# One stored mask instead of two in a four-layer graph-attention kernel: transposes of the negative mask, 0/1 tiles made on ScalarE, and the first adjacency rows cast during the operand stage

## The chip, the core and the metric

The kernel runs on one core of one Trainium2 chip. The metric is the device time of one execution in microseconds. All stages run one after another, with a barrier between them, so the time is the sum of the stages and a stage can be costed by itself. TensorE (PE) multiplies, VectorE (DVE) and ScalarE (ACT) work on tiles in SBUF and PSUM, and the sync engine (SP) issues nearly all DMAs, in program order, into one queue that the 16 DMA engines of the core serve.

## What is computed

`x` is 8192x128, `adj` is 8192x8192 of int32 zeros and ones (256 MB; about 0.8% ones, symmetric, with the diagonal). Four layers follow each other, each of the form `x = layernorm(x + layer(x, adj))`:

```
h = (x @ W.T).reshape(n, 4, 32)                       # layer 0: four heads
e = leaky_relu(h.a_src[:, None] + h.a_dst[None, :]);  e = where(adj == 0, -inf, e)
out0 = softmax(e, axis=1) @ h                         # per head

out1[i] = max over j with adj[i, j] of x[j]           # layer 1

e = leaky_relu(s_i + s_j.T) + where(adj > 0, 0, -1e9)
out2 = softmax(e) @ x                                 # layer 2

h = x @ W3; valid = (adj > 0) & (h.sum(1) != 0)       # layer 3
att = softmax(where(valid, leaky_relu(...), -1e9)), 0 outside valid
L = valid.sum(1); attention = where(att >= 1e-4, att, 0) * L, 0 where the row's top is <= 1e-4
out3 = elu(h + attention @ h)
```

## The kernel before

N = 8192 is cut into T = 64 tiles of P = 128 rows. The stages are `operands0`, `read_and_sum0`, `finish0`, `parts1`, `maxima1`, `finish1`, `attend` (layer 2), `finish2`, `attend` (layer 3, called with a threshold and therefore "gated") and `finish3`. Each is a `phase`: a block of five instruction streams with semaphores of its own, and a barrier behind it.

**The adjacency.** It is read once, in 256 pieces of 128 rows by 2048 columns (`part_of`). Each piece is loaded as int32 (`raw`, 1024 KB) and cast twice by ScalarE. `cast_one` gives a bf16 mask of 0 and 1, stored to the DRAM tensor `maskn` (512 KB a piece). `cast_neg` gives a bf16 mask that is 0 at an edge and NEG = -2^100 elsewhere, stored to `negn` (512 KB). Later stages that want the mask transposed (columns of the graph on the partitions) read `maskn` with transposing DMAs: `read_and_sum0` (L376), `maxima1` (L718) and the gated `attend` (`column_mask`). The two `attend` stages read rows of `negn` (`row_mask`).

**operands0** loads x, turns each of its 64 tiles on PE (L136), copies the turned tile out on ScalarE (L149), multiplies it with the weights (L141) and copies the product to `h` on DVE (L155). Then DVE builds the right-hand sides of layer 0 in four quarters (L281 to L291). Each quarter is 3168 KB, is written to `rhs0` by SP (L209), and its buffer `r3` is used again for the next quarter only when that write has landed.

**read_and_sum0** has an opening and eight chunks. In the opening, 36 pieces (`FIRST`: 32 that the first chunk needs, and 4 ahead) are loaded, cast twice and stored twice; no transposing DMA is issued before the last of them. A chunk is 1024 rows of the output (`CW`), and in it 64 steps run over the column tiles. A step takes one transposed mask tile of 128x1024 and one tile of right-hand sides (`rhs`, 214 KB), both kept in four buffers. DVE makes three masked comparisons (L435) and one product with the tile that ScalarE makes by a steep sigmoid (`side`, L484 and L440), and PE does 128 matmuls (L462, L466, L471). PE's counter `m1_used` gives buffers free: SP waits on it before the transpose and the right-hand side of three steps ahead, and ScalarE and DVE wait on it for the step before last. Every second step of chunks 0 to 6 also takes one more piece along: SP issues the load of a piece three ahead, then the two stores of the present piece. Thus 32 pieces go with each of chunks 0 to 5 and 28 with chunk 6, and chunk 7 has none. Once in a chunk, at its ninth step, SP also loads the 2048 KB of row scores of the next chunk (`scores`, L383), and at a chunk's end ScalarE stores 1584 KB of sums.

**maxima1** counts neighbours with matmuls of a prefix matrix on the turned mask (L746), and ScalarE copies the counts to `order` (L807). DVE compares them with a rank (L820), and PE and DVE walk through the neighbours (L755, L829). The gated **attend** multiplies turned mask tiles with a validity column on PE (L1222), so that the sum over a row is the number L of valid neighbours; **finish3** adds up those columns (L1344).

## Time and profile before

| | us |
|---|---|
| median of 3 runs | 11429.62 (11420.22 to 11430.43) |
| profiled execution, device time | 11455.58 |
| its span in the trace | 11453.8 |
| operands0 | 0 to 177 |
| read_and_sum0, opening | 177 to 382 |
| read_and_sum0, chunks 0 to 7 | 382 to 3176 |
| finish0, parts1 | 3176 to 3440 |
| maxima1 | 3440 to 7615 |
| finish1 | 7615 to 7780 |
| attend, layer 2 | 7780 to 9225 |
| finish2 | 9225 to 9430 |
| attend, layer 3 | 9430 to 11290 |
| finish3 | 11290 to 11454 |

Over the whole span PE is busy 83% of the time, DVE 84%, ACT 44%. Such shares mix stages with different limits. "DMA share" is the mean busy share of the 16 DMA engines; it can read a little over 1 where packets overlap. An idle time in the views has a releaser, which is the work whose end let the waiting instruction start.

### The profile page before, as it was taken

The numbers are of one execution on the slowest core, as the hardware profiler recorded it, in microseconds if no ns is written. First come the engines' busy times: TensorE is split into PE (matmuls) and PEld (weight loads), VectorE is DVE, ScalarE is ACT, GpSimd is POOL, SyncE is SP. The second block draws the span as 40 slices with busy tenths as digits, with TensorE's granted clock in tenths as the row PEclk, the third lists the DMA queues.
The fourth block names the chain that finished last, engine by engine and source line by source line (L and its number), as shares of the span: only waits on it lengthen the run. The fifth ranks groups of instructions, "written<-read, shape, count | busy, mean of one in ns | idle before, by whom it ended". The sixth has DMA issues, their size and how long they took to land. (4 is left out here: it accounts for less than half of the span.)

```text
span 11453.8 us, 303826 instructions
## 1 busy us (share of the span) xinstructions
PE 9458.8 (83%) x112534; PEld 7072.6 (62%) x112904; DVE 9619.2 (84%) x10885; ACT 5038.3 (44%) x4193; POOL 3.2 (0%) x6
## 2 busy tenths in 40 slices
PE   1588888888908999999999999956999937888884
PEld 0588888888903444444444444426999927888883
DVE  3577777777968888888888888878999959999996
ACT  3555555554201111111111111107999928888883
POOL 0000000000000000000000000000000000000000
PEclk6899999999959999999999999978999969999997
DMA  6999999999432111111111111113333327777774
GB/s 214 320 288 283 284 286 286 286 284 262 107 124 63 33 32 34 34 33 33 33 34 33 34 34 33 34 56 133 101 100 100 101 101 147 152 153 153 152 153 116
DMA packets 1984010, 1498.81 MB, mean 131 GB/s; under 512 B 1675042, under 2 KB 1808674, under 8 KB 1948452
## 3 DMA queue, kind: packets, MB, share of 16 engines
q1 hardware_dynamic: 1956644, 1467.15, 50.5%
q10 hardware_dynamic: 26752, 23.54, 0.7%
q8 instruction: 378, 6.19, 0.2%
q14 instruction: 236, 1.93, 0.1%
HBM read 747.97 MB, written 338.69 MB: 95 GB/s over the span
## 5 line engine op out<-in xcount | busy, mean ns | idle before, releaser
L755 PE MATMUL p_rowv<-p_hot,p_parts 128*128 x16568 | 3789.5, 380 | 151.1 <-issue 72.9
L755 PEld LDWEIGHTS p_rowv<-p_hot,p_parts 128*128 128x128 bf16 x16920 | 1602.4, 98 | 2277.1 <-issue 494.2
L829 DVE TENSOR_TENSOR p_best<-p_rowv,p_best x2050 | 2509.2, 1224 | 313.3 <-PE p_rowv L755 238.2
L435 DVE SCALAR_TENSOR_TENSOR p_s_m<-p_s_negs,p_s_d,p_s_mask 128x1024 bf16<-128x1024 f32 x1536 | 1881.6, 1281 | 756.6 <-DMA p_s_mask<-maskn 642.8
L807 ACT CAST p_order<-p_count 128x512 bf16<-128x512 f32 x1032 | 579.6, 588 | 3684.9 <-PE p_count L746 3533.5
L471 PE MATMUL p_s_acc<-p_s_rhs,p_s_m 128*128 128x66 bf16 x49152 | 2164.4, 193 | 22.1 <-issue 22.1
L1208 PE MATMUL p_acc<-p_vals,p_wT 128*128 128x128 f32 x16384 | 2040.0, 279 | 0.0
L1208 PEld LDWEIGHTS p_acc<-p_vals,p_wT 128*128 128x128 f32 x16384 | 1950.4, 195 | 0.7
L471 PEld LDWEIGHTS p_s_acc<-p_s_rhs,p_s_m 128*128 128x128 bf16 x49152 | 1892.1, 97 | 24.2 <-issue 24.2
L820 DVE TENSOR_SCALAR p_hot<-p_order,p_turn 128x1024 bf16 x2820 | 1316.4, 481 | 215.6 <-issue 185.6
L466 PE MATMUL p_s_acc<-p_s_rhs,p_s_mask 128*128 128x132 bf16 x12288 | 1413.8, 223 | 0.0
L462 PE MATMUL p_s_acc<-p_s_rhs,p_s_mask 128*128 128x64 bf16 x4096 | 789.2, 193 | 530.8 <-DVE p_s_m L440 526.6
L1193 PE MATMUL p_pT<-p_ident,p_v 128*128 128x128 f32 x8192 | 1103.2, 279 | 136.7 <-DVE p_v L1100 72.6
L1085 DVE CUSTOM_DVE_ANT_0 p_v<-p_dall,p_neg 128x2048 f32<-128x2048 f32 x512 | 1171.2, 2288 | 21.4 <-DMA p_neg<-negn 21.1
L1094 DVE SCALAR_TENSOR_TENSOR p_v<-p_v,p_low 128x2048 f32<-128x2048 f32 x512 | 1171.1, 2287 | 13.4 <-ACT p_v L1150 13.4
L484 ACT ACTIVATE p_s_side<-p_s_negs,p_s_steep 128x1024 bf16<-128x1024 f32 x512 | 588.9, 1150 | 1308.5 <-PE p_s_acc L471 1303.5
L1147 ACT ACTIVATE p_low<-p_v,p_off 128x2048 f32<-128x2048 f32 x512 | 1028.5, 2009 | 80.7 <-DVE p_off L1069 68.3
L1150 ACT ACTIVATE p_v<-p_v,p_off 128x2048 f32<-128x2048 f32 x512 | 1027.7, 2007 | 16.7
L1157 ACT COPY p_wT<-p_pT 128x1024 f32<-128x1024 f32 x896 | 886.6, 1007 | 284.2 <-PE p_acc L1208 249.5
L1193 PEld LDWEIGHTS p_pT<-p_ident,p_v 128*128 128x128 f32 x8192 | 917.3, 143 | 148.0 <-issue 146.1
L466 PEld LDWEIGHTS p_s_acc<-p_s_rhs,p_s_mask 128*128 128x128 bf16 x12288 | 767.0, 97 | 3.1 <-issue 3.1
L462 PEld LDWEIGHTS p_s_acc<-p_s_rhs,p_s_mask 128*128 128x128 bf16 x4096 | 401.6, 98 | 555.8 <-DVE p_s_m L440 550.8
(203 smaller groups left out, 4155.4 us busy)
## 6 DMA issues: line engine op xcount, KB each, us to landing
p_s_raw<-in_adj SPq DMA_DIRECT2D x256, 1024.0 KB, 6.6
p_neg<-negn SPq DMA_DIRECT2D x512, 512.0 KB, 4.1
maskn<-p_s_one SPq DMA_DIRECT2D x256, 512.0 KB, 8.5
negn<-p_s_neg SPq DMA_DIRECT2D x256, 512.0 KB, 9.4
p_s_rhs<-rhs SPq DMA_DIRECT2D x512, 214.0 KB, 3.5
p_s_negs<-rows SPq DMA_DIRECT2D x8, 2048.0 KB, 16.4
rhs<-p_o_r SPq DMA_DIRECT2D x4, 3168.0 KB, 10.4
sums<-p_s_st ACTq DMA_DIRECT2D x8, 1584.0 KB, 16.8
```

What stands on the lines that cost most here:

```text
L435: nc.vector.scalar_tensor_tensor(m1[:, k % 2, hd], negs[:, ch % 2, hd], hd_cols[:, bass.ds(i * STEPS + k, 1), hd:hd + 1].rearrange("p a c ...
L462: nc.tensor.matmul(acc[:, t, U0W:U0W + T], mask[:, k, tile], rhs[:, k, RW:], start=False, stop=False, skip_group_check=True)
L466: nc.tensor.matmul(acc[:, t, W2:U0W].rearrange("p (h c) -> p h c", c=HW), mask[:, k, tile], both[:, :, 1], start=False, stop=False, skip_g ...
L471: last = nc.tensor.matmul(acc[:, t, hd * 2 * HW:(hd + 1) * 2 * HW], m1[:, k % 2, hd, tile], rhs[:, k, lo:lo + 2 * HW], start=False, stop=F ...
L755: last = nc.tensor.matmul(rowv[:, bass.ds(s % ROWS, 1), h].rearrange("p a c -> p (a c)"), parts[:, part, pair * 2 + side], hot[:, side, ba ...
L820: return nc.vector.tensor_scalar(hot[:, side, bass.ds(s % RING, 1)].rearrange("p a c -> p (a c)"), order[:, k, side], turn[:, bass.ds(rank ...
L829: nc.vector.tensor_tensor(cols_, rowv[:, bass.ds((s + ROWS - LAG) % ROWS, 1)].rearrange("p a h c -> p (a h c)"), cols_, ALU.max).then_inc( ...
L1085: nc.vector.tensor_tensor_reduce(out=v[:, n % VS], in0=dall[:, q * QW:(q + 1) * QW], in1=neg[:, n % NS], scale=1.0, scalar=4 * NEG, op0=AL ...
L1094: nc.vector.scalar_tensor_tensor(v[:, n % VS], v[:, n % VS], 0.0, low[:, n % 2], ALU.max, ALU.max, accum_out=zpart[:, t, q:q + 1]).then_in ...
L1147: nc.scalar.activation(low[:, n % 2], v[:, n % VS], ACT.Exp, bias=off[:, 1, t:t + 1], scale=SLOPE).then_inc(high_ok, 1)
L1193: last = nc.tensor.transpose(pT[:, g % PS, b * P:(b + 1) * P], v[:, n % VS, c:c + P], ident[:])
L1208: last = nc.tensor.matmul(acc[:, t % 2, :P], wT[:, g % WS, b * P:(b + 1) * P], vals[:, j], start=False, stop=j == T - 1, skip_group_check= ...
```

## The change

1. **One stored mask.** `maskn`, `cast_one` and their stores are gone. Each piece is cast once, to `neg`, and stored once, to `negn`.
2. **Transposes read `negn`.** In `read_and_sum0` SP's `step` is split in two. `turned(g)` issues the transposing DMA into `negt` (four buffers) and waits for `mask_ok`, which counts the tiles that ScalarE has converted. `operands(g)` loads the right-hand sides and still waits for PE's `m1_used`. ScalarE's new `show` makes the 0/1 tile `mask` from `negt` by 1 - negt/NEG, two steps ahead of the step in which DVE and PE use it. SP issues `turned` four steps ahead, before it was three.
3. **The first 36 pieces** are loaded, cast and stored within `operands0`, through rings of three buffers. SP's writes of that stage (`rhs0`, `ab0` and others) now stand between the stores of given pieces. ScalarE does the casts there, and DVE takes over the copies of turned tiles that ScalarE did. The opening of `read_and_sum0` has no pieces any more.
4. **maxima1**: PE counts on the negative mask, and ScalarE's copy of the counts becomes an activation with a scale of -1/NEG and a bias column that turns the sum back into a count.
5. **Layer 3**: PE sums the negative mask, and `finish3` turns the sum back. It loads the validity column, adds it up on DVE and over the partitions on GpSimd, and applies one more small DVE operation to the 64 sums of each partition.

```
@@ operands0, SP (new)
+            def load(q):
+                if q >= RING:
+                    sp.wait_ge(cast_ok, q - RING + 1)
+                sp.dma_start(raw[:, q % RING], part_of(adj_t, q)).then_inc(raw_in[q % RING], 16)
+            def store(q):
+                sp.wait_ge(cast_ok, q + 1)
+                sp.dma_start(part_of(negn, q), neg[:, q % RING]).then_inc(neg_st[q % RING], 16)
+            for q in range(RING - 1):
+                load(q)
+            for q in range(FIRST):
+                if q + RING - 1 < FIRST:
+                    load(q + RING - 1)
+                store(q)
...
+                if q in (15, 18, 21, 24):
+                    store_rhs((q - 15) // 3)
+                if q == 13:
+                    sp.wait_ge(dcol_ok, 1)
+                    sp.wait_ge(e_ok, 4)
+                    sp.dma_start(ab0, e[:, 0:2]).then_inc(e_st, 16)
...
@@ operands0, ScalarE
-            scalar(act)
...
+            for q in range(FIRST):
+                r = q % RING
+                act.wait_ge(raw_in[r], (q // RING + 1) * 16)
+                if q >= RING:
+                    act.wait_ge(neg_st[r], q // RING * 16)
+                nc.scalar.activation(neg[:, r], raw[:, r], ACT.Copy, bias=NEG, scale=-NEG).then_inc(cast_ok, 1)
...
@@ read_and_sum0, SP
             def store(q):
-                sp.wait_ge(cast_ok, q * 2 + 2)
-                sp.dma_start(part_of(maskn, q), one[:, q % RING]).then_inc(one_st[q % RING], 16)
+                sp.wait_ge(cast_ok, q - FIRST + 1)
                 sp.dma_start(part_of(negn, q), neg[:, q % RING]).then_inc(neg_st[q % RING], 16)
-            def step(g):
+            def turned(g):
                 ch, j = divmod(g, T)
                 r = g % STEPS
                 if g >= STEPS:
+                    sp.wait_ge(mask_ok, g - STEPS + 1)
...
+                sp.dma_start_transpose(negt[:, r], negn_rows[ch * CW:(ch + 1) * CW, j * P:(j + 1) * P]
+                                       ).then_inc(negt_in[r], 16)
+            def operands(g):
+                if g >= STEPS:
                     sp.wait_ge(m1_used, 2 + g - STEPS + 1)
...
+                sp.dma_start(rhs[:, g % STEPS], rhs0[:, g % T]).then_inc(rhs_in[g % STEPS], 16)
@@ read_and_sum0, ScalarE
+            def show(r, filled):
+                act.wait_ge(negt_in[r], filled * 16)
+                nc.scalar.activation(mask[:, r], negt[:, r], ACT.Copy, bias=1.0, scale=-1.0 / NEG).then_inc(mask_ok, 1)
...
                 for k in range(2 * STEPS):
-                    r = k // 2
                     side_of(ch, ch * T + i * 2 * STEPS + k, k, steep[:, bass.ds(i * 2 * STEPS + k, 1)])
-                    if more and k % 2 == 0:
-                        free(r, (FIRST // RING + ch * (NPC // RING) + i) * 16)
-                        cast_one(r)
+                    if k < ahead:
+                        show((k + 2) % STEPS, ch * NI + i * 2 + (k + 2) // STEPS + 1)
                     if more and k % 2 == 1:
+                        r = k // 2
+                        free(r, (ch * (NPC // RING) + i) * 16)
                         cast_neg(r)
@@ maxima1, ScalarE
-                    nc.scalar.copy(order[:, q % RING, b, h * SUB:(h + 1) * SUB], count[:, n % 2]).then_inc(order_ready, 1)
+                    nc.scalar.activation(order[:, q % RING, b, h * SUB:(h + 1) * SUB], count[:, n % 2], ACT.Identity,
+                                         bias=turn[:, 2 * P + 2:], scale=-1.0 / NEG).then_inc(order_ready, 1)
@@ finish3, GpSimd and DVE
+            nc.gpsimd.partition_all_reduce(some[:, 1:2], some[:, 0:1], P, RADD).then_inc(all_ok, 1)
...
+            link(nc.vector.tensor_scalar(stat[:, 0], stat[:, 0], -1.0 / NEG, some[:, 1:2], ALU.mult, ALU.add))
```

The order of the instructions shows what moved. First, SP's queue in a chunk, two steps and one piece. Before, `mask` is the transposed tile and `one` and `neg` are the two casts:

```order
L376 DMA_TRANSPOSE p_s_mask<-maskn 128x1024
L378 DMA p_s_rhs<-rhs 128x856
L376 DMA_TRANSPOSE p_s_mask<-maskn 128x1024
L378 DMA p_s_rhs<-rhs 128x856
L361 DMA p_s_raw<-in_adj 128x2048
L365 DMA maskn<-p_s_one 128x2048
L366 DMA negn<-p_s_neg 128x2048
```

The same two steps now, with `negt` the transposed tile:

```order
L433 DMA_TRANSPOSE p_s_negt<-negn 128x1024
L439 DMA p_s_rhs<-rhs 128x856
L433 DMA_TRANSPOSE p_s_negt<-negn 128x1024
L439 DMA p_s_rhs<-rhs 128x856
L419 DMA p_s_raw<-in_adj 128x2048
L423 DMA negn<-p_s_neg 128x2048
```

One store of a pair has gone; the transpose now stands four steps ahead of its use, one more than the right-hand side beside it.

Second, ScalarE in a chunk, the same two steps. Before, `side` is the sigmoid tile:

```order
L484 ACTIVATE p_s_side<-p_s_negs,p_s_steep 128x1024
L493 CAST p_s_one<-p_s_raw 128x2048
L483 REGISTER_ALU
L484 ISA
L484 ACTIVATE p_s_side<-p_s_negs,p_s_steep 128x1024
L496 ACTIVATE p_s_neg<-p_s_raw 128x2048
```

Now:

```order
L549 ACTIVATE p_s_side<-p_s_negs,p_s_steep 128x1024
L559 ACTIVATE p_s_mask<-p_s_negt 128x1024
L548 REGISTER_ALU
L549 ISA
L549 ACTIVATE p_s_side<-p_s_negs,p_s_steep 128x1024
L559 ACTIVATE p_s_mask<-p_s_negt 128x1024
L562 ACTIVATE p_s_neg<-p_s_raw 128x2048
```

The cast to `one` has gone, and a conversion of a turned tile stands behind the sigmoid of each step, ahead of the cast of the piece in the second of them.

Third, SP's queue in operands0, from the piece behind which the first quarter of `rhs` is written to the second quarter, where `o_r` is `r3`:

```order
L234 DMA rhs<-p_o_r 128x16x792
L226 DMA p_o_raw<-in_adj 128x2048
L230 DMA negn<-p_o_neg 128x2048
L226 DMA p_o_raw<-in_adj 128x2048
L230 DMA negn<-p_o_neg 128x2048
L226 DMA p_o_raw<-in_adj 128x2048
L230 DMA negn<-p_o_neg 128x2048
L234 DMA rhs<-p_o_r 128x16x792
```

Before, the four writes of quarters stood there one behind the other (L209 x4). Now three pieces stand between two of them, and eleven pieces behind the fourth.

## Rows read from the trace of the kernel before

**Rows 1.** Busy time by stretch: chunks 1 and 7, maxima1, attend of layer 3

```profile
core 0: us, PE busy (x) PEld busy (x) DVE busy (x) ACT busy (x) POOL busy (x), PEclk, DMA share, GB/s
738.00:1093.00 355.00, 306.73 (x8208) 300.43 (x8208) 273.58 (x259) 191.88 (x136) 0.00 (x0) 0.98 1.08 286
2872.00:3176.00 304.00, 299.71 (x8204) 296.11 (x8203) 272.16 (x256) 77.77 (x75) 0.00 (x0) 0.99 0.44 101
3440.00:7615.00 4175.00, 3966.02 (x17615) 1707.14 (x17984) 3633.17 (x4871) 579.65 (x1032) 0.00 (x0) 0.99 0.17 36
9430.00:11290.00 1860.00, 1586.01 (x16446) 1541.56 (x16447) 1804.86 (x1854) 1498.21 (x1025) 0.00 (x0) 0.95 0.74 151
```

**Rows 2.** Waits in chunks 1 to 6: us in total, times, longest

```profile
DVE p_s_m L435 <- DMA p_s_mask<-maskn: 381.7, 157, 10.9
PEld p_s_acc L462 <- DVE p_s_m L440: 293.5, 159, 10.2
```

**Rows 3.** SP's timeline in chunk 2: start, duration of the issue, line

```profile
1150.09 10.69 SPq L376 DMA_TRANSPOSE p_s_mask<-maskn  x1
...
1179.66 3.83 SPq L376 DMA_TRANSPOSE p_s_mask<-maskn  x1
...
1201.28 4.75 SPq L376 DMA_TRANSPOSE p_s_mask<-maskn  x1
```

**Rows 4.** Landing of the transposes issued at 1179.66, 1184.65, 2881.91, a view each

```profile
DMA to landing us min/median/max: 9.6/9.6/9.6
...
DMA to landing us min/median/max: 6.1/6.1/6.1
...
DMA to landing us min/median/max: 3.0/3.0/3.0
```

**Rows 5.** Stretches, columns as in group 1: middle of chunk 7, late opening

```profile
2900.00:3150.00 250.00, 250.00 (x6940) 248.69 (x6937) 231.56 (x218) 62.56 (x55) 0.00 (x0) 1.00 0.46 104
300.00:360.00 60.00, 0.00 (x0) 0.00 (x0) 0.00 (x0) 45.19 (x26) 0.00 (x0) 0.50 1.02 424
```

**Rows 6.** Copies that end chunks 5, 6 and 7: ns, first and last start

```profile
L532 ACT COPY p_s_st<-p_s_acc x8: 543/579/624, 2518.8 to 2521.8; 128x460 f32<-128x460 f32 x8
L532 ACT COPY p_s_st<-p_s_acc x8: 543/579/622, 2869.5 to 2872.5; 128x460 f32<-128x460 f32 x8
L532 ACT COPY p_s_st<-p_s_acc x8: 543/579/623, 3172.9 to 3176.0; 128x460 f32<-128x460 f32 x8
```

**Rows 7.** Timelines of SP and DVE: opening of read_and_sum0, first comparison of chunk 0

```profile
176.72 1.28 SPq L361 DMA_DIRECT2D p_s_raw<-in_adj  x3
...
212.50 0.34 SPq L365 DMA_DIRECT2D maskn<-p_s_one  x1
...
218.33 0.34 SPq L365 DMA_DIRECT2D maskn<-p_s_one  x1
...
381.70 3.68 DVE L435 SCALAR_TENSOR_TENSOR p_s_m<-p_s_negs,p_s_d,p_s_mask 128x1024 bf16<-128x1024 f32 x3 [193.03 <-DMA p_s_mask<-maskn]
```

**Rows 8.** Writes of rhs quarters in operands0, line L209; DVE's wait; landing

```profile
L209 SPq DMA_DIRECT2D rhs<-p_o_r x4: 359/366/401, 89.6 to 164.0; - x4
...
  DVE p_o_r L288: 9.6, 3
...
DMA to landing us min/median/max: 10.4/10.4/11.2
```

**Rows 9.** Groups by line: busy us, mean ns, idle before and releaser

```profile
L484 ACT ACTIVATE p_s_side<-p_s_negs,p_s_steep 128x1024 bf16<-128x1024 f32 x512 | 588.9, 1150 | 1308.5 <-PE p_s_acc L471 1303.5 <-ACT p_s_st L532 4.9
L807 ACT CAST p_order<-p_count 128x512 bf16<-128x512 f32 x1032 | 579.6, 588 | 3684.9 <-PE p_count L746 3533.5 <-remote 151.3
L496 ACT ACTIVATE p_s_neg<-p_s_raw 128x2048 bf16<-128x2048 int32 x256 | 485.8, 1898 | 0.0
L1344 DVE TENSOR_REDUCE p_stat<-p_near 128x64 f32<-128x4096 f32 x1 | 7.4, 7412 | 48.6 <-DMA p_h<-h 48.6
```

More of the change, by code:

```diff
@@ L52, in build @@
     IDLE = 2
-    HB = T // 2
-    GB = 8 if HB % 8 == 0 else 4
-    NG = HB // GB
+    PIECE = N // 4
+    NPC = CT * 4
+    FIRST = NPC + 4
+    ALL = NC * NPC
     U0W = 3 * HEADS * HW
@@ L221, in _ @@
             sp.wait_ge(r_st, 16 * (T // QT))
+            for r in range(RING):
+                sp.wait_ge(neg_st[r], FIRST // RING * 16)
         @blk.gpsimd
@@ L299, in _ @@
             nc.tensor.matmul(pW[:, 1, :2 * HEADS], Wn[:], heads[:], start=True, stop=True).then_inc(w_mm, 1)
-            tensor(pe)
+            pe.wait_ge(w_ok, 1)
+            nc.tensor.transpose(pT[:, 0, :P], X[:, 0], ident[:]).then_inc(pT_ready, 1)
+            for n in range(T):
+                if n + 1 < T:
+                    if n:
+                        pe.wait_ge(xT_ready, n)
+                    nc.tensor.transpose(pT[:, (n + 1) % 2, :P], X[:, n + 1], ident[:]).then_inc(pT_ready, 1)
+                pe.wait_ge(xT_ready, n + 1)
+                if n >= 2:
+                    pe.wait_ge(h_ready, n - 1)
+                nc.tensor.matmul(pH[:, n % 2, :P + 2 * HEADS], xT[:, n % 2], Wx[:], start=True,
+                                 stop=True).then_inc(pH_ready, 1)
             pe.wait_ge(negs_ok, 1)
@@ L337, in read_and_sum0 @@
                                     "sto", "cast_ok", "tally", "full_st"))
-        mask_in = [sem(f"s_mi{r}") for r in range(STEPS)]
+        mask_ok = sem("s_mask_ok")
+        negt_in = [sem(f"s_ti{r}") for r in range(STEPS)]
         rhs_in = [sem(f"s_hi{r}") for r in range(STEPS)]
@@ L384, in scores @@
                              ).then_inc(negs_in[ch % 2], 16)
-            for q in range(RING - 1):
-                load(q)
+            turned(0)
+            turned(1)
             sp.dma_start(hd_cols[:], d0_cols).then_inc(loaded, 16)
             scores(0)
-            for q in range(FIRST):
-                load(q + RING - 1)
-                store(q)
+            turned(2)
+            turned(3)
             for g in range(STEPS - 1):
-                step(g)
+                operands(g)
+            for q in range(FIRST, FIRST + RING - 1):
+                load(q)
             for ch in range(NC):
@@ L397, in _ @@
                     q = piece_at(ch, j)
-                    if ch * T + j + STEPS - 1 < NC * T:
-                        step(ch * T + j + STEPS - 1)
+                    g = ch * T + j
+                    if g + STEPS < NC * T:
+                        turned(g + STEPS)
+                    if g + STEPS - 1 < NC * T:
+                        operands(g + STEPS - 1)
                     if q is not None:
@@ L690, in maxima1 @@
         pre = sb("pre", [P, P], BF16)
[L691 removed]
+        turn = sb("turn", [P, 2 * P + 3], F32)
         ends = sb("ends", [1, 2, NQ1], I32)
```

142 lines of the change are left out of this document (80 added, 62 removed).

## The prediction

> **What bounds the kernel now.** The stages follow one another, so I first read the busy times by stretch and asked in each stage which engine or queue is full. In maxima1 PE is busy 3966 of 4175 us, in the attend of layer 3 DVE is busy 1805 of 1860 us [rows 1]. Those stages are set by engines whose work the change hardly touches. In read_and_sum0 it is otherwise. Chunk 1 lasts 355 us with the DMA share at 1.08. Chunk 7 does the same 64 steps without any piece of the adjacency in 304 us, and its DMA share is 0.44 [rows 1]. In the middle of chunk 7 PE is busy for the whole stretch; 6940 matmuls in 250 us at 128 a step make 4.61 us a step, at a granted clock of 1.00, that is the upper level of 2.4 GHz [rows 5]. So about 52 us of each of the first seven chunks are DMA.
>
> The waits say how this reaches PE: DVE waits for the transposed mask, 157 times, and PE then waits for DVE [rows 2]. SP's timeline says why the mask is late. In chunk 7 a transpose lands 3.0 us after issue. In a busy chunk the one that stands right behind the two stores lands after 9.6, the next one after 6.1 [rows 4]. Its issue alone takes 3.8 us [rows 3], which is a queue that pushes back. Two turns of SP's loop (two steps and one piece each) take 1201.28 - 1179.66 = 21.62 us, so 10.81 for one, where PE wants 2 x 4.61 = 9.22. Checking it over a chunk: 32 x 10.81 = 346 us, and the scores and sums of a chunk, some 3.7 MB at 424 GB/s, 9 us more. That gives 355, the measured length. The chunks are bound by the amount of DMA work.
>
> The opening is DMA too: from its first load at 176.72 to the first comparison at 381.70 [rows 7] are 205 us, in which PE and DVE do nothing, at 424 GB/s [rows 5].
>
> **The opening goes, -192 us.** The 205 us fall. In their place stands a short start: two transposes, the scores and two more transposes in the queue, then ScalarE's first conversions. Bounds: 3.0 us landing of a transpose on an idle queue [rows 4] plus 2.1 MB of scores at 424 GB/s (5 us) is 8; 20 us if the scores behind transposes land as slowly as the transpose that stood behind scores was issued (10.7 us) [rows 3]. I take 13, nearer to the idle queue, since nothing else is in it. 205 - 13 = 192 (185 to 197).
>
> **The 36 pieces go to operands0, +44 us.** That stage computes until 164 us, and its DMA is mostly idle until then. A piece now is 1.57 MB (a load of 1024 KB and a store of 512 KB), 3.7 us at 424 GB/s. The first load can go out at about 16 us, so some 16 pieces are through at 85. But SP is one queue in program order: behind pieces 15, 18, 21 and 24 it waits for DVE's four quarters of rhs, which come at 89.6 and then every 25 us until 164.0 [rows 8]. Three pieces (11 us) stand in each gap of 25, so SP idles, and the DMA with it. Behind the last quarter eleven pieces remain: 9 loads, 11 stores and the quarter itself are 9.44 + 5.77 + 3.24 = 18.45 MB, 43.5 us at 424 GB/s. The quarters themselves come later, since DVE waits for each write to land (9.6 us in three waits, landing 10.4 [rows 8]) and a piece now stands in that queue: 1.05 to 1.57 MB more, about 3 us each, 9 in all. So the fourth is issued at 173, the queue is empty at 217, and with 4 us of drain and barrier the next stage starts at 221 and not at 177: +44. If the DMA were never idle, all of the stage's 75 MB would take 178 us: +6. If the pieces of the tail go at the 5.8 us of the early opening (212.50 to 218.33 [rows 7]), 64 us instead of 36: +72. I take 44 as SP's order is fixed and the rate is that of the same kind of traffic. DVE's 64 extra copies lie beside PE's transposes, with DVE idle for most of that stretch; ScalarE is free there.
>
> **Chunks 0 to 6, -309 us.** Each turn loses a store of 0.524 MB. At the opening's rate it costs 1.24 us, at the mixed rate of the chunk, 286 GB/s [rows 1], 1.83. So the turn's DMA work falls from 10.81 to 9.57 or 8.98 us, against PE's 9.22: the two limits meet. By the first price a chunk takes 356 - 32 x 1.24 = 316 us. By the second DMA has room, PE sets the pace, and the chunk is chunk 7's 303.5 us [rows 6] plus the hitch behind the scores. There DVE waits up to 10.9 us now [rows 2], and the earlier issue should take half of it, which makes 308.5. I take the middle, 312. Chunks 0 to 5 last from 381.70 to 2521.8 [rows 6, 7], 2140.1 us, and become 6 x 312 = 1872: -268.1. Chunk 6 (350.7 us [rows 6], four pieces fewer) becomes 310: -40.7. Chunk 7 has no piece and stays. As bounds for a chunk I take 303.5 and 325; the latter is 1 us a store, as if stores were the cheap part of a piece.
>
> **The new link in the mask's path, 0 as long as it closes.** ScalarE now stands between transpose and mask. Per step it has the sigmoid of 1150 ns, the conversion, and half a cast of 1898 ns [rows 9]. The trace has no conversion from 128x1024 bf16; it lies between half a cast (0.95) and the sigmoid (1.15), I take 1.0. That is 3.1 us of 4.61, so ScalarE isn't full. But it is an in-order queue, and a loop closes over two steps: SP's store waits for the cast, the transpose behind the store waits for SP, ScalarE's conversion waits for the transpose, and the next cast stands behind the conversion. Its length is 0.4 (issue of the store) + landing + 1.0 + 1.9 + 0.1 of handoffs = landing + 3.4. To stay below 9.22 the landing must stay below 5.8 us. With only its store ahead it is 3.0 + 1.2 = 4.2, and while SP waits for the cast the queue works off the rest, so I expect the loop to close with about 1.5 us to spare. Against DVE the conversions are two steps early.
>
> **The rest, 0.** In maxima1 the scale and bias take the place of a copy of 588 ns; 1032 of these make 580 of 4175 us, and ScalarE waits for PE nearly all the time [rows 9]. Even 0.2 us more on each leaves it idle. Both kinds of transposes read as many bytes as before. In layer 3 DVE is full, and a late turned tile only delays PE. In finish3 the validity sum lies beside a wait of 48.6 us for loads [rows 9]; one small DVE operation adds 0.3 us.
>
> **Sum.** -192 + 44 - 268.1 - 40.7 + 0.3 = -456.5 us. The profiled execution, 11455.6 us, would become 10999.1. It is 26 us over the median of the runs, 11429.6; I forecast that median less the same sum: **10973 us**.
>
> **A rule against the row.** The late opening moves 424 GB/s of loads and stores mixed [rows 5]. The Trainium skill (DMA: Bandwidth & Descriptors, "Where 436 GB/s comes from") says that between HBM and SBUF the HBM side, about 358 GB/s, is what binds. By that the tail in operands0 would take 51.5 us and not 43.5, and the forecast be 8 us later; the trace doesn't agree, and I keep the row.
>
> **Rivals.** (1) PE sets the chunks fully: the mixed price holds, or a transpose is cheaper than the queue makes it look. The trace speaks for it by the 0.44 share of chunk 7, against it by 10.81 us in which one piece at 424 GB/s accounts only for 4.95. With 305.5 us a chunk: -307.1 - 45.2 instead of -308.8, total -500, **10930**. The skill's same page ("Latency and other measured facts") gives 261 GB/s for a transpose, which makes one of 0.26 MB 1.0 us, while the turn leaves 2.4 for it; by the page PE would win.
> (2) The loop closes late: a landing of 7 us, a little over the 6.1 of the lighter transposes now [rows 4], makes 10.4 us a turn and, with the 10 us that a chunk has outside its turns (356 - 346), 343 a chunk and 338 for chunk 6. The chunks then give 82 + 13, the total is -242, **11187**.
> (3) Slower: the landing stays at 9.6 us [rows 4], since the queue remains deep. The loop is 13.0 us a turn, a chunk 426, chunk 6 411: +416 + 60 - 148 = +328, **11758**. It outweighs the rest from a chunk of 378 us, that is a turn of 11.5 and a landing of 8.1 us. Against it: SP can't keep the queue deep while it waits for the cast.
> (4) The gain of the opening is given back in operands0: -192 + 72, with 325 a chunk (323 in chunk 6) -190 - 28, -338 in all, **11092**. That is the poor end of the forecast's own case.
>
> **How the numbers follow.** Forecast 0.52 (with its poor end, case 4, from 10900 to 11092), case (1) 0.28 (10878 at 303.5 us a chunk and +6 in operands0), case (2) 0.13, case (3) 0.05, 0.02 for a slower end that I haven't named. The range, 10880 to 11130, takes in the first two and the start of (2). A measurement tells 0.2%, 23 us, from no change. All cases but (3) and the last are faster: 0.93; slower 0.06; same 0.01.
>
> **What would show it.** Right: first comparison of chunk 0 near 235 us; chunks of 305 to 316; DMA share still over 0.9 in them; DVE's mask waits gone or short; SP idle in operands0 between 100 and 170 us and eleven pieces behind the last quarter. Wrong: chunks of 340 or more with ScalarE idle before its conversion, waiting for the transpose (2, 3); DMA share well below 1 in chunks of 305 (1); any change of maxima1 or of either attend beyond a few us.

## The result, and the profile after

| | before | after | forecast |
|---|---|---|---|
| median of the runs, us | 11430.0 (11420.2 to 11430.4) | 11006.6 (10997.2 to 11010.2) | 10973 (10880 to 11130) |
| profiled execution, us | 11455.6 | 11007.1 | 10999.1 |
| its span, us | 11453.8 | 11005.3 | |

The ratio is 0.963, with a 95% interval of 0.9614 to 0.9647. The kernel is 423.4 us faster by the medians and 448.5 by the two profiled executions. The forecast gain was 456.5, so the time came out 33.6 us later than forecast, inside the range.

Read stage by stage, the two traces differ by these amounts:

| stretch | measured | forecast |
|---|---|---|
| first DMA of read_and_sum0, 176.72 to 226.57 | +49.9 | +44 |
| from there to the first comparison, 205.0 to 15.8 | -189.2 | -192 |
| chunks 0 to 5, 2140.1 to 1863.0 | -277.1 | -268.1 |
| chunk 6, 350.7 to 308.9 | -41.8 | -40.7 |
| chunk 7, 303.5 to 306.8 | +3.3 | 0 |
| finish2, in which the projection is 9 us longer | +8.6 | 0 |
| all else | -2.2 | +0.3 |

Busy time by stretch of the kernel after, columns as in [rows 1]. The rows are chunk 1, chunk 7, maxima1, the attend of layer 3 and the tail of operands0:

```profile
556.00:863.00 307.00, 302.79 (x8208) 296.94 (x8208) 275.64 (x259) 195.19 (x169) 0.00 (x0) 0.99 0.98 277
2411.00:2718.00 307.00, 304.31 (x8211) 298.40 (x8209) 272.83 (x257) 135.91 (x135) 0.00 (x0) 0.99 0.43 99
2985.00:7160.00 4175.00, 3988.63 (x17984) 1706.41 (x17984) 3629.97 (x4871) 681.13 (x1032) 0.00 (x0) 0.99 0.17 36
8975.00:10835.00 1860.00, 1579.81 (x16377) 1537.48 (x16378) 1804.57 (x1856) 1495.79 (x1024) 0.00 (x0) 0.95 0.74 153
176.00:226.00 50.00, 0.00 (x0) 0.00 (x0) 0.00 (x0) 17.18 (x9) 0.00 (x0) 0.50 0.96 369
```

Chunk 1 lasts 307 us and PE is busy for 303 of them; before it was 307 of 355 [rows 1]. Chunk 7, which has no piece, lasts as long (307). The DMA share of chunk 1 is still 0.98, though PE and not the DMA sets its length. A share near 1 does not say that the DMA is the limit. Maxima1 and the attend are as before [rows 1].

Copies that end chunks 5, 6 and 7 of the kernel after (ns, first and last start), against [rows 6]:

```profile
L598 ACT COPY p_s_st<-p_s_acc x8: 543/579/622, 2102.3 to 2105.3; 128x460 f32<-128x460 f32 x8
L598 ACT COPY p_s_st<-p_s_acc x8: 542/578/622, 2411.1 to 2414.2; 128x460 f32<-128x460 f32 x8
L598 ACT COPY p_s_st<-p_s_acc x8: 543/579/622, 2717.9 to 2720.9; 128x460 f32<-128x460 f32 x8
```

The length of a chunk is read from the first of these copies to the first of the next chunk. Chunks 1 to 5 are 307.1, 310.2, 308.2, 312.8 and 310.4 us; they were 355.2, 359.9, 356.1, 356.7 and 355.7.

Waits of the kernel after in chunks 1 to 5 (us in total, times, longest), against [rows 2]:

```profile
ACT p_s_mask L559 <- DMA p_s_negt<-negn: 47.6, 17, 6.6
PEld p_s_acc L527 <- DVE p_s_m L505: 25.6, 10, 3.3
```

[Rows 2] count chunks 1 to 6; in chunks 1 to 5 alone the trace of before has 325.9 us in 136 waits of DVE for the transposed mask and 249.0 us in 137 waits of PE for DVE. DVE's waits for a transpose are gone. What waits for one now is ScalarE, 17 times, and PE's waits for DVE have shrunk to 25.6 us in 10. The longest ones stand behind the burst of scores, as SP's timeline in chunk 2 shows (start, duration of the issue, line), against [rows 3]:

```profile
1208.03 0.43 SPq L419 DMA_DIRECT2D p_s_raw<-in_adj  x1
1211.69 0.34 SPq L423 DMA_DIRECT2D negn<-p_s_neg  x1
1212.07 1.52 SPq L433 DMA_TRANSPOSE p_s_negt<-negn  x1
...
1217.33 0.42 SPq L419 DMA_DIRECT2D p_s_raw<-in_adj  x1
...
1221.38 0.44 SPq L444 DMA_DIRECT2D p_s_negs<-rows  x1
1221.87 3.49 SPq L433 DMA_TRANSPOSE p_s_negt<-negn  x1
...
1226.95 4.29 SPq L433 DMA_TRANSPOSE p_s_negt<-negn  x1
```

A turn is 1217.33 - 1208.03 = 9.30 us. SP stands still between its load and its store (from 1208.46 to 1211.69), because the cast isn't ready; a transpose takes 1.5 us to issue and not 3.8 to 10.7 [rows 3]. Behind the scores the issues are long again and that turn takes 14.6 us (1217.33 to 1231.91, the next load). The transposes of chunk 1 and the conversions behind them:

```profile
L433 SPq DMA_TRANSPOSE p_s_negt<-negn x64: 1159/1506/4335, 564.2 to 857.7; - x64
...
DMA to landing us min/median/max: 3.7/4.2/10.5
```

```profile
L559 ACT ACTIVATE p_s_mask<-p_s_negt x64: 1039/1041/1057, 559.0 to 852.3; 128x1024 bf16<-128x1024 bf16 x64
```

The landing is 4.2 us in the median over all transposes of the chunk. The forecast figure of 4.2 was for the one behind the store, and over chunks 1 to 5 that one lands in 4.9 in the median. The conversion takes 1.04 against 1.0.

The start of read_and_sum0 after, from the timelines of SP and DVE, against [rows 7]:

```profile
226.57 3.47 SPq L433 DMA_TRANSPOSE p_s_negt<-negn  x2
...
230.72 0.42 SPq L444 DMA_DIRECT2D p_s_negs<-rows  x1
231.19 10.51 SPq L433 DMA_TRANSPOSE p_s_negt<-negn  x2
...
242.33 2.48 DVE L500 SCALAR_TENSOR_TENSOR p_s_m<-p_s_negs,p_s_d,p_s_mask 128x1024 bf16<-128x1024 f32 x2 [6.67 <-DMA p_s_negs<-rows]
```

The 205 us have become 15.8, and what ends last is the scores, 11.6 us after their issue.

SP's timeline in operands0 after, ahead of the fourth write of a quarter of rhs:

```profile
166.22 0.34 SPq L230 DMA_DIRECT2D negn<-p_o_neg  x1
175.31 0.37 SPq L234 DMA_DIRECT2D rhs<-p_o_r  x1
```

The writes of quarters there, the wait for them, and their landing, against [rows 8]:

```profile
L234 SPq DMA_DIRECT2D rhs<-p_o_r x4: 370/371/382, 97.2 to 175.3; - x4
...
  DVE p_o_r L345: 13.3, 3
...
DMA to landing us min/median/max: 11.2/11.5/13.1
```

SP waits about 9 us before each quarter (the last time from 166.56 to 175.31), as foreseen. The fourth quarter goes out at 175.3 (forecast 173), and 51.3 us pass until the next stage's first DMA.

### The profile page after: what moved, and what is told of

The parts are those of the page before. It is cut to its first block and busy times, and to the rows that moved or that the text cites. A ratio compares the mean times of both kernels' runs of the same rounds, so it can differ in the third digit from the quotient of the medians.

```text
span 11005.3 us, 304562 instructions
## 1 busy us (share of the span) xinstructions
PE 9486.8 (86%) x112903; PEld 7077.0 (64%) x112904; DVE 9644.3 (88%) x10951; ACT 5151.6 (47%) x4385; POOL 3.6 (0%) x7
## 5 line engine op out<-in xcount | busy, mean ns | idle before, releaser
L873 ACT ACTIVATE p_order<-p_count,p_turn 128x512 bf16<-128x512 f32 x1032 | 681.1, 686 | 3584.4 <-PE p_count L812 3584.2
L500 DVE SCALAR_TENSOR_TENSOR p_s_m<-p_s_negs,p_s_d,p_s_mask 128x1024 bf16<-128x1024 f32 x1536 | 1881.9, 1280 | 220.7 <-PE p_s_acc L536 213.6
L531 PEld LDWEIGHTS p_s_acc<-p_s_rhs,p_s_mask 128*128 128x128 bf16 x12288 | 764.7, 97 | 1.0 <-issue 1.0
L1167 DVE SCALAR_TENSOR_TENSOR p_v<-p_v,p_thr 128x2048 f32<-128x2048 f32 x256 | 599.9, 2345 | 0.0
## 6 DMA issues: line engine op xcount, KB each, us to landing
rhs<-p_o_r SPq DMA_DIRECT2D x4, 3168.0 KB, 11.5
```

Source lines behind the costliest of these rows:

```text
L500: nc.vector.scalar_tensor_tensor(m1[:, k % 2, hd], negs[:, ch % 2, hd], hd_cols[:, bass.ds(i * STEPS + k, 1), hd:hd + 1].rearrange("p a c ...
L531: nc.tensor.matmul(acc[:, t, W2:U0W].rearrange("p (h c) -> p h c", c=HW), mask[:, k, tile], both[:, :, 1], start=False, stop=False, skip_g ...
```

## The experiments

Each ratio is against runs of the kernel before on the same chip. Short diffs show an edit against the kernel named.

**before_again.** The kernel before, unchanged, for a second trace.

> The kernel before, unchanged, for a second profiled execution. The first one was 11455.6 us where the timed runs had a median of 11430.0; the changed kernel's profiled execution (11007.1) lies at its median (11006.6). Theory A: recording costs time where the DMA engines are full, as in chunks 0 to 6 of the kernel before (share 1.08) and not in those of the changed kernel (0.98). Then this profile is near 11455 again and the chunks are 355 to 360 us again. Theory B: the first profile was one slow execution; then this one is within 8 us of 11430, and the stage in which it differs is the one that varies.

Measured: 11431.8 us, ratio 1.000 (0.999 to 1.0011). Its profiled execution took 11441.3 us where the first took 11455.6. Its chunks 1 to 5 are 353.0, 355.1, 353.3, 352.7 and 352.4 us, 17 us less in sum than in the first trace. So the profile on which the sum was made had chunks some 3 us longer than another profile of the same code, and the chunks account for all of the difference between the two executions.

**lean_before.** The kernel before without its second store: is the store alone the gain in the chunks, or does it need the early issue and ScalarE's conversion?

```diff
-                sp.dma_start(part_of(negn, q), neg[:, q % RING]).then_inc(neg_st[q % RING], 16)
...
-                        cast_neg(r)
...
-                    sp.dma_start(neg[:, n % NS], negn[t, :, q * QW:(q + 1) * QW]).then_inc(neg_in[n % NS], 16)
+                    sp.dma_start(neg[:, n % NS], maskn[t, :, q * QW:(q + 1) * QW]).then_inc(neg_in[n % NS], 16)
```

> The kernel before, with the cast to the negative mask and its store left out; the attend stages read the 0/1 mask in its place, so their values are not the reference's. One store less per piece, everything else as before: transposes three steps ahead, no conversion on ScalarE, the opening in its place. Theory 1 (DMA work): a turn falls to 9.0 to 9.6 us, chunks to 305 to 316, the opening from 205 to about 148 us (36 pieces at 3.7 us); total 11430 - 57 - 300 = about 11070. Theory 3 (the earlier issue is needed): chunks stay above 330 us, with DVE waiting for the mask as in the kernel before, total above 11180.

Measured: 11083.7 us, ratio 0.9696 (0.968 to 0.9712). Chunks 1 to 5 take 310.6, 310.9, 310.4, 311.0 and 308.2 us, the same as after, with turns of 9.2 us. The first comparison comes at 333.2 us and not at 242.3 as after, since the opening is still there; that is why the total stays 77 us over after. Its wait of DVE for the mask from 738 to 2500 us, against 325.9 us in 136 times in chunks 1 to 5 of before:

```profile
DVE p_s_m L434 <- DMA p_s_mask<-maskn: 20.3, 6, 4.8
```

The store does it. The early issue and the conversion on ScalarE add nothing to the chunks and cost them nothing. (A cast of a piece went too, but ScalarE waited for PE nearly all the time.)

**double_store.** The kernel after, with each piece of the chunks stored a second time, so that a turn moves the bytes that it moved before.

```diff
+                sp.dma_start(part_of(copyn, q), neg[:, q % RING]).then_inc(copy_st[q % RING], 16)
                 sp.dma_start(part_of(negn, q), neg[:, q % RING]).then_inc(neg_st[q % RING], 16)
```

> The changed kernel, with each of the 220 pieces of the chunks stored twice, to negn and to a second DRAM tensor that nothing reads, so that the DMA work of a turn (two steps and one piece) is that of the kernel before, while ScalarE's conversion and the earlier issue stay. Theory 1 (DMA work bounds the turn): a turn takes 10.8 us again, chunks 0 to 5 go from 309 to 350 to 356 us, total about 11320. Theory 2 (the loop store, transpose, conversion, cast, store bounds it once the queue is deep): landing 9.6 us behind the stores, a turn of 13 us, chunks near 426, total near 11800, with ScalarE idle before its conversions. Theory 3 (the gain came from the earlier issue and not from the store): chunks stay at 309 to 315, total 11010 to 11050.

Measured: 11148.5 us, ratio 0.9752 (0.9735 to 0.9768), 142 us over after. The chunks are 329.7 to 334 us. They hold the bytes of before and are over 20 us shorter. One turn, on SP and on ScalarE:

```profile
1306.46 2.23 SPq L436 DMA_TRANSPOSE p_s_negt<-negn  x1
...
1311.48 0.43 SPq L421 DMA_DIRECT2D p_s_raw<-in_adj  x1
1314.82 0.32 SPq L425 DMA_DIRECT2D copyn<-p_s_neg  x1
...
1315.66 2.18 SPq L436 DMA_TRANSPOSE p_s_negt<-negn  x1
```

```profile
1311.94 1.06 ACT L564 ACTIVATE p_s_mask<-p_s_negt 128x1024 bf16<-128x1024 bf16 x1 [3.32 <-DMA p_s_negt<-negn]
1312.90 1.89 ACT L567 ACTIVATE p_s_neg<-p_s_raw 128x2048 bf16<-128x2048 int32 x1
```

This is the loop of the prediction, closing late: the transpose issued at 1306.46 lands 5.5 us later, ScalarE waits 3.32 us for it, converts, casts, and SP's stores and the next transpose follow at 1315.66. The turn is landing + 3.7. So the loop exists. This turn is no longer than PE's own, but other landings are longer, up to 8 us and more, and the turn grows with them: over chunks 1 to 5, without the turns that hold the scores, the mean landing behind the stores is 6.2 us and the mean turn 10.0 (median 9.5). The amount of DMA work, as the prediction had it, should have made it 10.8.

**double_castfirst.** The same with ScalarE's cast ahead of its conversion, so that SP's store no longer waits for a transpose.

```diff
-                    if k < ahead:
-                        show((k + 2) % STEPS, ch * NI + i * 2 + (k + 2) // STEPS + 1)
                     if more and k % 2 == 1:
...
                         cast_neg(r)
+                    if k < ahead:
+                        show((k + 2) % STEPS, ch * NI + i * 2 + (k + 2) // STEPS + 1)
```

> The kernel double_store, with ScalarE's cast of a piece ahead of the conversion of the turned tile in every second step and not behind it. In double_store the loop is read off the trace: a transpose issued at 1306.46 lands 5.5 us later, the conversion starts at 1311.94, the cast ends and the stores go out at 1314.82, the next such transpose at 1315.66, a turn of landing + 3.7 us, 9.8 us on average, chunks of 332. With the cast ahead, the cast doesn't wait for the transpose, and the loop is open. Theory L (the loop sets the turn of double_store): turns fall towards PE's 9.2, chunks to 312 to 322, total 11150 - 100 = 11050. Theory W (the DMA work of two stores takes 9.8 us): chunks stay at 332, total 11150. Theory D (what keeps double_store below the kernel before is that SP pauses for the cast, and the queue behind it stays short): with less of a pause turns go back to 10.7, chunks to 350, total 11280.

Measured: 11331.5 us, ratio 0.9909 (0.9893 to 0.9926). With the loop opened, the kernel is 183 us slower. Its chunks take 355 to 359.5 us, like before. SP never stands still (1.2 us of 330), and a transpose behind the stores takes it about 4 us to issue. The transposes land in 9.5 us in the median instead of 5.4. In double_store the pause ahead of the stores was worth more than the wait cost.

**paced_before.** Both casts of the kernel before in the second step of a turn, to make such a pause there.

```diff
-                    if more and k % 2 == 0:
+                    if more and k % 2 == 1:
```

> The kernel before, with both casts of a piece in the second step of a turn (before: one in the first, one in the second). The bytes and the order of SP's queue are the same, but SP now pauses ahead of the two stores, as in double_store, since the casts end about 5 us after PE has finished the step before. In the kernel before SP never pauses in a chunk, and a turn takes 10.7 us; in double_store it pauses 3.3 us in a turn, and the same bytes take 9.8. Theory D (the long queue itself makes the turn long): chunks fall from 353 to about 330, total 11430 - 160 = 11270. Theory E (the transpose's earlier issue is what helps double_store; here a pause makes the transpose three steps ahead later still): chunks stay or grow, 353 to 370, total 11430 to 11550.

Measured: 11421.7 us, ratio 0.999 (0.9981 to 1.0). Inconclusive: the casts end at 1310.6 and SP comes to the stores only at 1313.7, so that no pause arose.

**drained_before.** The kernel before, with one wait added on SP, ahead of the two stores, for the landing of the transpose that it issued last.

```diff
                             load(q + RING - 1)
+                        landed = ch * T + j + 3
+                        if landed < NC * T:
+                            sp.wait_ge(mask_in[landed % STEPS], (landed // STEPS + 1) * 16)
                         store(q)
```

> The kernel before, with one wait more in SP's queue: ahead of the two stores of a piece SP waits until the transpose issued just ahead of that piece's load has landed. Bytes, order and everything else are as before. In paced_before the pause never came about, since SP was later at the stores than the casts; this wait makes one by force, of 1.4 us or more in the long turns of the kernel before (transpose issued at 1184.65, landed 6.1 us later, the stores issued at 1189.4). Theory D (the long queue makes the turn long, and the pause shortens it): turns of 10.7 fall to 9.8 to 10.2, chunks from 353 to 325 to 340 us, total 11270 to 11340. Theory E (only the earlier issue or the conversion on ScalarE helped double_store): the wait comes on top, turns of 11 to 12, total 11450 to 11700.

Measured: 11304.4 us, ratio 0.9885 (0.9869 to 0.9902): a wait that is added makes the kernel 127 us faster. SP's timeline, and the same stretch of SP in before_again below it:

```profile
1300.36 0.43 SPq L361 DMA_DIRECT2D p_s_raw<-in_adj  x1
1302.23 0.34 SPq L365 DMA_DIRECT2D maskn<-p_s_one  x1
...
1303.09 2.59 SPq L376 DMA_TRANSPOSE p_s_mask<-maskn  x1
```

```profile
1303.88 0.43 SPq L361 DMA_DIRECT2D p_s_raw<-in_adj  x1
1304.35 0.43 SPq L365 DMA_DIRECT2D maskn<-p_s_one  x1
...
1305.31 4.37 SPq L376 DMA_TRANSPOSE p_s_mask<-maskn  x1
```

The pause is 1.4 us (1300.79 to 1302.23), the transpose behind the stores takes 2.6 us to issue and not 4.4, and the turn falls from 10.7 to about 10.0 us in the median.

**emptied_before.** The same wait and a second one, for the landing of the load just issued.

```diff
+                        if q + RING - 1 < ALL:
+                            sp.wait_ge(raw_in[(q + RING - 1) % RING], ((q + RING - 1) // RING + 1) * 16)
```

> As drained_before, and ahead of the stores SP waits also for the piece's load issued just before (three pieces ahead) to land, so that the queue is empty once in a turn. Theory D: a turn of about 10 us (stores 0.9, transpose and right-hand side 2.9, the second pair 2.0, load 0.4, its landing 4), not longer than the 10.7 of the kernel before in spite of the idle DMA, total 11250 to 11430. Theory E, or a turn that is set by DMA work after all: the emptying costs its 3 to 4 us of idle DMA in each turn, turns of 13 to 14, chunks above 420, total above 11900.

Measured: 11873.0 us, ratio 1.0391 (1.0374 to 1.0408), with turns of 12.5 to 13.4 us.

**held_after and held_load.** The wait of drained_before in two other places: behind the two stores, and ahead of the load.

```diff
                         store(q)
+                        landed = ch * T + j + 3
+                        if landed < NC * T:
+                            sp.wait_ge(mask_in[landed % STEPS], (landed // STEPS + 1) * 16)
```

> The kernel before with the wait of drained_before (SP waits once a turn for the landing of the transpose that it issued last) moved by two issues: it stands behind the two stores, ahead of the next transpose, and not ahead of the stores. Nothing is left out. drained_before took 10.0 us a turn instead of 10.7 and 11304 us. Theory Q (what costs is the length of the queue that SP feeds without a stop, wherever the stop stands): the same gain, turns of 9.9 to 10.2 us, chunks of 330 to 340, 300 to 308 GB/s, 11280 to 11330 us. Theory O (what costs is stores that run beside the transpose issued ahead of them; only a stop between the two helps): here the stores are again issued behind a transpose that hasn't landed, so turns of 10.6 to 10.8, chunks of 350 to 356, 11400 to 11440 us. Since the stop also puts a gap between stores and the next transpose, a middle value (342 to 348 a chunk) would say that both count.

> The kernel before with the same wait once a turn for the landing of the transpose issued last, moved by one issue the other way: it stands ahead of the load of the next piece, so neither the load nor the two stores run beside that transpose. Nothing is left out. Theory Q: 10.0 us a turn again or a little more, since one load less is queued while SP stands; a load of 1.05 MB at the chunk's rate is 2.5 to 3.5 us of work, so at worst the DMA runs dry for that long and a turn becomes 11 to 12 us; chunks of 333 to 385. Theory O: as in drained_before the stores are clear of the transpose, and the load too: turns of 9.6 to 10.0, chunks of 325 to 337, 11230 to 11310 us. DMA share below 1 in the chunks would say that the queue ran dry.

Measured: held_after 11431.8 us, ratio 0.9999 (0.999 to 1.0009), turns of 10.7 us; held_load 11755.6 us, ratio 1.0279 (1.0262 to 1.0296), turns of 12.1 us. SP's timeline of held_after:

```profile
1304.05 0.44 SPq L366 DMA_DIRECT2D negn<-p_s_neg  x1
1304.95 4.04 SPq L376 DMA_TRANSPOSE p_s_mask<-maskn  x1
```

Here SP stands still for 0.46 us, behind the stores, and the issue of the transpose is as long as ever. SP's timeline of held_load, where SP has stood still until 1299.01:

```profile
1299.01 0.33 SPq L361 DMA_DIRECT2D p_s_raw<-in_adj  x1
1299.39 0.43 SPq L365 DMA_DIRECT2D maskn<-p_s_one  x1
```

Busy time by stretch from 1280 to 1380 us, in this order: held_after, drained_before, held_load, double_store, double_castfirst:

```profile
1280.00:1380.00 100.00, 87.30 (x2414) 86.21 (x2411) 77.73 (x75) 55.90 (x38) 0.00 (x0) 1.00 1.08 286
```

```profile
1280.00:1380.00 100.00, 92.40 (x2554) 91.20 (x2551) 84.80 (x81) 58.86 (x40) 0.00 (x0) 1.00 1.09 304
```

```profile
1280.00:1380.00 100.00, 82.83 (x2142) 81.87 (x2139) 69.74 (x67) 48.16 (x34) 0.00 (x0) 0.93 0.95 254
```

```profile
1280.00:1380.00 100.00, 94.16 (x2526) 93.05 (x2522) 84.47 (x80) 55.80 (x47) 0.00 (x0) 0.97 1.07 308
```

```profile
1280.00:1380.00 100.00, 85.93 (x2237) 82.07 (x2234) 76.61 (x73) 56.03 (x53) 0.00 (x0) 0.98 1.08 281
```

All five move the same bytes in a turn, as the kernel before does (287 GB/s in that stretch of before_again) and emptied_before (246). The rate goes from 246 to 308 GB/s. The share is 1.07 to 1.09 at 281 as well as at 308 GB/s. The pause helps only between the load and the stores (drained_before by the added wait, double_store by the wait for the cast). Behind the stores a stop gives nothing. Ahead of the load it leaves the engines short of work (share 0.95), and with the load waited for as well it is worse (0.85). So the theory that a stop anywhere would do, since it shortens the queue, gets no support from held_after: its next transpose also goes out only when the one ahead has landed. But that stop was shorter than that of drained_before (0.46 against 1.4 us), and no run separates its place from its length completely. The theory that it is enough to keep both load and stores clear of the transpose falls with held_load.

Two readings are left of what costs the time: stores that are issued while the transpose ahead of them is under way, or stores that are issued right behind the load. Length times DMA share says for how long the DMA engines were busy with the same 509 MB of chunks 1 to 5:

| run | length, us | share | engines busy, about, us | SP's mean stop between load and stores, us |
|---|---|---|---|---|
| before_again | 1767 | 1.07 | 1900 | 0.1 |
| held_after | 1767 | 1.07 | 1900 | 0.1 |
| held_load | 2010 | 0.96 | 1930 | 0.04 |
| double_castfirst | 1788 | 1.08 | 1920 | 0.1 |
| drained_before | 1675 | 1.09 | 1820 | 1.5 |
| double_store | 1660 | 1.07 | 1780 | 2.9 |
| emptied_before | 2095 | 0.82 | 1720 | 6.7 |

The longer the stores stand behind the load, the less time the engines need for the same bytes. In held_load the transpose ahead has landed before the stores go out, but they follow the load at once, and the engines are busy for as long as in before_again. That speaks for the second reading and against the first. It isn't shown to be the cause: no run holds the stores back behind the load while a transpose is still on its way, and why it costs stays open.

**late_rhs.** The kernel after, with two pieces more in each gap between the writes of rhs in operands0.

```diff
-                if q in (15, 18, 21, 24):
-                    store_rhs((q - 15) // 3)
+                if q in (16, 21, 26, 31):
+                    store_rhs((q - 16) // 5)
```

> The changed kernel, with the four writes of rhs quarters in operands0 placed behind pieces 16, 21, 26 and 31 of the first 36 and not behind 15, 18, 21 and 24. If SP's order is what makes that stage 50 us longer (SP idle 9 us before each of the last three quarters, 51 us of tail behind the fourth), then five pieces fill each gap of 25 us, four remain behind the last quarter, the stage ends near 200 us and not at 227, and the total falls by about 26 us to 10981. If instead DVE's chain of quarters is drawn out by the fuller queue (landing of a quarter from 11.5 to over 15 us), half of that or less.

Measured: 10998.1 us, ratio 0.9619 (0.9603 to 0.9635), 8.5 us under after. The next stage starts at 211.1 and not at 226.6, 15.5 us earlier. The wait for its quarters, and their landing:

```profile
  DVE p_o_r L345: 22.7, 3
...
DMA to landing us min/median/max: 13.8/14.2/15.7
```

The stall is SP's order, as the prediction said. Some 10 of the 26 us don't come, since each quarter now has more pieces ahead of it: it lands 14.2 us after issue and not 11.5, DVE waits 22.7 us and not 13.3, and the fourth quarter is issued 9.4 us later. Of the 15.5 us that the stage gives, 8.5 reach the medians; the intervals of the two ratios overlap, so it is the trace and not the total that shows the gain.

**split_scores.** The kernel after, with the scores of the next chunk in four parts at steps 8, 16, 24 and 32 of the chunk.

```diff
-                    if j == 2 * STEPS and ch + 1 < NC:
-                        scores(ch + 1)
+                    if j in (8, 16, 24, 32) and ch + 1 < NC:
+                        scores(ch + 1, [j // 8 - 1])
```

> The changed kernel, with the 2048 KB of scores of the next chunk loaded in four parts of 512 KB, at steps 8, 16, 24 and 32 and not all at step 8. In the changed kernel the turn with that load is 15.9 us long against 9.3 of the others (878 to 1174 us), followed by two shorter ones that take back some 2 us. If the burst is what costs it, chunks fall from 309.5 to about 305, total 11006 - 28 = 10978. If the two short turns already give back all that PE needs, nothing changes (11006).

Measured: 10979.5 us, ratio 0.96 (0.9584 to 0.9616), 27 us under after. Chunks 1 to 6 take 305.7 to 306.9 us. Nearly all that chunks 0 to 6 had over PE's own pace was this burst.

**best.** Both, with the scores of chunk 0 issued ahead of the first transposes.

> The changed kernel with three edits: rhs quarters written behind pieces 16, 21, 26 and 31 (measured alone: 8 us), scores in four parts (28 us if split_scores shows it), and in the opening of read_and_sum0 the scores issued ahead of the first two transposes (the first comparison waits for them until 15.8 us after the stage's first DMA; 5 us less). If they add up: 11006 - 41 = 10965. If the hitch behind the scores isn't worth anything: 10993.

Measured: 10959.3 us (10955 to 10964), ratio 0.9586 (0.957 to 0.9602), 47 us under after; the first comparison comes at 221.8 us. Its busy time over 310 us of chunks 2 and 3, beside which before_again has PE busy for 265 us:

```profile
950.00:1260.00 310.00, 306.19 (x8303) 299.67 (x8301) 278.48 (x263) 196.09 (x170) 0.00 (x0) 0.99 1.00 276
```

PE is busy for 306 of the 310 us, so little is left to gain there from the DMA.

## Point by point

- **What bounds the kernel.** The step "The chunks are bound by the amount of DMA work" failed. It was read from 32 turns of 10.81 us and a share of 1.08. The same bytes pass in turns of 10.0 to 10.1 us in the mean, against 10.7 in before_again, when SP is held back between load and stores (double_store, drained_before). So about 0.6 us of each turn (127 us over 220 pieces) was not the amount of work but the way SP fed the queue. The agreement of 346 + 9 with 355 us proved nothing: it set a measured turn against a measured chunk.
- **The opening, -192.** Right: -189.2. The scores took 11.6 us to land and not the 5 of an idle queue, and the two transposes behind them took 10.51 us to issue, as in the slow bound. The sum held nearly (15.8 for 13), because the first comparison needs only the scores and the first pair.
- **operands0, +44.** Right in part: three pieces in a gap, SP still for some 9 us, eleven pieces behind the last quarter. The size was 49.9. The fourth quarter came 2.3 us late, and that is so near only because two errors offset each other. The 9 us that the prediction put on DVE's waits for the quarters' writes were 3.7 (9.6 to 13.3). But the first quarter already came 7.6 us late, at 97.2 and not 89.6, from a term that the prediction put at nothing, "ScalarE is free there". The exponentials that DVE needs stand in ScalarE's queue behind the cast of the eleventh piece, and DVE waits 12.93 us for them (rows below). The pieces were late because the issue of one load, behind the store of the tile `which`, held SP for 15.37 us. The tail with drain and barrier took 51.3 us instead of 48. The rule of the Trainium skill (DMA: Bandwidth & Descriptors, "Where 436 GB/s comes from"), about 358 GB/s, was one reason to doubt the tail. The rows show 369 GB/s in the tail, and 381 over the 113 us from 98 to 211 us in late_rhs, so they don't agree with 358 as a ceiling, but the tail didn't reach the 424 taken either.

```profile
29.26 15.37 SPq L226 DMA_DIRECT2D p_o_raw<-in_adj  x1
...
74.45 0.42 DVE L328 TENSOR_TENSOR p_o_z<-p_o_h,p_o_c 128x256 f32<-128x256 f32 x1 [12.93 <-ACT p_o_e L280]
```

- **Chunks 0 to 6, -309.** Measured -319. "The two limits meet" was nearly right for the wrong reason: the turn is 9.3 us, PE's pace. The middle value of 312 was 1.5 us too long (chunks 0 to 5 took 310.5 on average), and the prediction put it between a DMA price and PE's; in fact PE sets all turns but the one with the scores. Of the rivals (1), that PE sets the chunks, describes the mechanism best, though its 305.5 us came only once the scores were split.
- **The new link, 0.** Right that it closes, with less room than forecast: the landing behind the store is 4.9 us (forecast 4.2), the conversion 1.04 (1.0), and the loop that double_store shows is landing + 3.7 and not + 3.4. That makes 8.6 us, 0.7 below the turn and not 1.5. The second store in double_store shows what happens without that room: a landing of 6.2 in the mean, and 142 us more. Rival (2) needed a landing of 7, rival (3) one of 8.1; neither came.
- **The rest, 0.** Right for maxima1: the operation with scale and bias takes 686 ns (row below) and not 588 [rows 9], within the 0.2 us allowed, and ScalarE waits for PE as before. Missed: finish2, below, and chunk 7, which was 3.3 us longer. Some 1.1 us of that are the granted clock, 0.83 over the first 20 us of the chunk and not 0.91; before_again has 0.83 there too and takes 304.5. The other 2.2 come with the change: chunk 7 takes 305.7 or more in all six kernels with ScalarE's conversion, and 304.8 or less in the eight without. A step in its middle takes PE 4.64 us (6893 matmuls in 250 us, second row) and not the 4.61 of [rows 5]. Why is open.

```profile
L873 ACT ACTIVATE p_order<-p_count,p_turn 128x512 bf16<-128x512 f32 x1032 | 681.1, 686 | 3584.4 <-PE p_count L812 3584.2
...
2440.00:2690.00 250.00, 249.96 (x6893) 247.50 (x6891) 229.94 (x217) 112.28 (x108) 0.00 (x0) 1.00 0.46 104
```

- **From the sum to the forecast.** Against the profiled execution the sum gives 10999.1, and 11007.1 was measured: 8.0 us off. The other 26 us of the miss come from the step "I forecast that median less the same sum". The excess of the profiled execution over the median sat largely in the chunks that the change shortens (17 us between two traces of the same code), and the median has no such excess for it to save: with the new chunk set against chunks of 353 us, the sum would have been about 20 us smaller.

Busy time of the projection in finish2, before and then after, the code being the same:

```profile
9318.90:9358.90 40.00, 31.77 (x192) 23.46 (x192) 16.72 (x65) 14.13 (x64) 0.00 (x0) 0.95 0.25 106
```

```profile
8863.60:8912.70 49.10, 42.47 (x192) 31.76 (x192) 17.64 (x64) 14.70 (x64) 0.00 (x0) 0.68 0.20 86
```

The same 192 matmuls took 9 us more at a granted clock of 0.68 than at 0.95; in the first 25 us of it the clock was at 0.50, the lower level of 1.2 GHz. It isn't the change: from the first to the last matmul of it are 38 us in the trace of before, 41 in before_again and lean_before, and 49 in drained_before, all with this projection. The run of after has 48.

## What to carry to other kernels

When a stage looks full of DMA, its turn length and DMA share don't say whether the amount of bytes or the order of the queue sets it. Hold the bytes and change when the queue is fed: here one added wait, between a load and the stores behind it, was worth 127 us. And where a change shortens a stage, take that stage's length from an execution close to the median, or correct it, before the saving goes against the median. A burst that is put into a stage with a tight turn (2.1 MB of scores) costs less in four parts.

## What the runs showed that I had not expected

- A wait added on the issuing queue made the kernel faster by 1.15%; the same wait two issues later changed nothing, and one issue earlier cost 2.8%.
- The rate at which the same mix of transfers passes went from 281 to 308 GB/s with the DMA share at 1.07 to 1.09 throughout.
- The issue of a transpose takes SP 1.16 us on a light queue, 1.5 in a turn of the kernel after, and 3.2 to 4.5 in a queue that never pauses.
- Twice the stores (double_store) cost 142 us, and taking away the wait that came with them cost 183 more.
